# Output biases of four stages: from products with a row of ones to GpSimd additions to the residual rows

## What was changed

The product with the row of ones is left out in all four stages. The bias is loaded into all 128 partitions instead of one, and GpSimd adds it to the 8 chunks of x_tok (128x512 each) in place, as soon as the stage's small inputs are there; a new semaphore counts these additions, and VectorE waits on it before it adds a chunk's product. In multilevel_attention the additions stand behind GpSimd's first two rounds of copies, and VectorE waits for all 8 of them before its first addition.

```diff
@@ -595,18 +595,19 @@
 def project_out(nc, g):
     with Phase(nc, "out") as ph:
         woT = ph.sb("woT", [P, D])
-        bo = ph.sb("bo", [1, D])
+        bo = ph.sb("bo", [P, D])
         slot = ph.sb("slot", [P, 2, MIXED_TILES, D])
         mixT = ph.sb("mixT", [P, 2, CH])
         p_t = [ph.ps(f"t{i}", [P, CH]) for i in range(2)]
         p_y = [ph.ps(f"y{i}", [P, CH]) for i in range(2)]
+        s_bias = ph.sem("bias")
         s_in, s_slot, s_t, s_tc, s_y, s_res = (ph.sem("in"), ph.two("slot"), *(ph.sem(n) for n in ("t", "tc", "y", "res")))
         INS = 2
         with nc.Block() as block:
             @block.sync
             def _(sp):
                 sp.dma_start(woT[:], g.dram["L0_attn_woT"][:, :]).then_inc(s_in, 16)
-                sp.dma_start(bo[:], g.dram["L0_attn_bo_row"][:, :]).then_inc(s_in, 16)
+                sp.dma_start(bo[:], g.dram["L0_attn_bo_row"].rearrange("a d -> (a d)").partition_broadcast(P)).then_inc(s_in, 16)
 
                 rows = g.mixed.rearrange("a (r t) d -> (a r) (t d)", t=D // BIAS_DH)
                 with sp.Fori(0, BATCH) as b:
...
@@ -635,9 +636,15 @@
                         pe.wait_ge(s_res, b * 2)
                         for j in range(MIXED_TILES):
                             at = p_y[u][:, j * P:(j + 1) * P]
-                            pe.matmul(at, mixT[:, u, j * P:(j + 1) * P], woT[:], start=True, stop=False)
-                            mm = pe.matmul(at, g.ones[0:1, :], bo[:], start=False, stop=True)
+                            mm = pe.matmul(at, mixT[:, u, j * P:(j + 1) * P], woT[:], start=True, stop=True)
                         mm.then_inc(s_y, 1)
+
+            @block.gpsimd
+            def _(pool):
+                pool.wait_ge(s_in, 16 * INS)
+                for c in range(NCH):
+                    x = g.x_tok[:, c * 4:(c + 1) * 4, :]
+                    pool.tensor_tensor(x, x, bo[:].unsqueeze(1).to_broadcast([P, 4, D]), ALU.add).then_inc(s_bias, 1)
 
             @block.scalar
             def _(act):
...
@@ -652,6 +659,7 @@
                 with dve.Fori(0, BATCH) as b:
                     for u in range(2):
                         c = b * 2 + u
+                        dve.wait_ge(s_bias, c + 1)
                         dve.wait_ge(s_y, c + 1)
                         x = g.x_tok[:, bass.ds(c * MIXED_TILES, MIXED_TILES), :]
                         dve.tensor_tensor(x, p_y[u][:].rearrange("p (j d) -> p j d", d=D), x, ALU.add).then_inc(s_res, 1)
...
@@ -685,12 +693,13 @@
         w1T = ph.sb("w1T", [P, HID])
         w2T = ph.sb("w2T", [P, HT, D])
         b1 = ph.sb("b1", [P, HT])
-        b2 = ph.sb("b2", [1, D])
+        b2 = ph.sb("b2", [P, D])
         hidden = ph.sb("hidden", [P, 2, HT, CH])
         hid = [ph.ps(f"hid{j}", [P, CH]) for j in range(HT)]
         out = [ph.ps(f"out{i}", [P, CH]) for i in range(2)]
         s_w, s_mag, s_sgn, s_alpha, s_mul = ph.sem("w"), ph.sem("mag"), ph.sem("sgn"), ph.sem("alpha"), ph.sem("mul")
         s_bin, s_turn, s_wT = ph.sem("bin"), ph.sem("turn"), ph.sem("wT")
+        s_bias = ph.sem("bias")
         s_hid, s_gelu = ph.sem("hid"), ph.sem("gelu")
         s_out, s_sum = ph.two("out"), ph.two("sum")
         with nc.Block() as block:
...
@@ -700,8 +709,15 @@
                              g.dram["L0_ffn_w1"].rearrange("(j p) d -> p j d", p=P)).then_inc(s_w, 16)
                 sp.dma_start(w[:, 1, :], g.dram["L0_ffn_w2"][:, :]).then_inc(s_w, 16)
                 sp.dma_start(b1[:], g.dram["L0_ffn_b1T"][:, :]).then_inc(s_w, 16)
-                sp.dma_start(b2[:], g.dram["L0_ffn_b2"].rearrange("(a d) -> a d", a=1)).then_inc(s_w, 16)
+                sp.dma_start(b2[:], g.dram["L0_ffn_b2"].partition_broadcast(P)).then_inc(s_w, 16)
                 ph.clear_before(sp)
+
+            @block.gpsimd
+            def _(pool):
+                pool.wait_ge(s_w, 64)
+                for c in range(NCH):
+                    x = g.x_tok[:, c * 4:(c + 1) * 4, :]
+                    pool.tensor_tensor(x, x, b2[:].unsqueeze(1).to_broadcast([P, 4, D]), ALU.add).then_inc(s_bias, 1)
 
             @block.scalar
             def _(act):
...
@@ -744,6 +760,7 @@
                 dve.tensor_copy(w2T[:].rearrange("p j d -> p (j d)"), hid[1][:]).then_inc(s_wT, 1)
                 with dve.Fori(0, NCH // 2) as it:
                     for s in range(2):
+                        dve.wait_ge(s_bias, it * 2 + (s + 1))
                         dve.wait_ge(s_out[s], it + 1)
                         x = g.x_tok[:, bass.ds((it * 2 + s) * 4, 4), :]
                         dve.tensor_tensor(x, out[s][:].rearrange("p (i d) -> p i d", i=4), x, ALU.add)\
...
@@ -771,10 +788,9 @@
                     pe.wait_ge(s_sum[s], it)
                     for i in range(4):
                         y = out[s][:, i * D:(i + 1) * D]
-                        pe.matmul(y, g.ones[0:1, :], b2[:], start=True, stop=False)
                         for j in range(HT):
                             mm = pe.matmul(y, hidden[:, s, j, i * P:(i + 1) * P], w2T[:, j, :],
-                                           start=False, stop=(j == HT - 1))
+                                           start=(j == 0), stop=(j == HT - 1))
                     mm.then_inc(s_out[s], 1)
 
                 up(0, first=True)
...
@@ -944,13 +960,14 @@
         up_T = ph.sb("up_T", [RANK, UP])
         up_auxT = ph.sb("up_auxT", [UP, D])
         base = ph.sb("base", [P, D])
-        bias = ph.sb("bias", [1, D])
+        bias = ph.sb("bias", [P, D])
         inner = ph.sb("inner", [RANK, D])
         outer = ph.sb("outer", [UP, D])
         weight = ph.sb("weight", [P, D])
         xs = ph.sb("xs", [P, 2, CH])
         p_w = [ph.ps(f"w{i}", [P, D]) for i in range(3)]
         p_y = [ph.ps(f"y{i}", [P, CH]) for i in range(2)]
+        s_bias = ph.sem("bias")
         s_in, s_p, s_w = ph.sem("in"), ph.sem("p"), ph.sem("w")
         s_xs, s_y, s_res = ph.two("xs"), ph.two("y"), ph.two("res")
         with nc.Block() as block:
...
@@ -960,8 +977,15 @@
                                (up_T, g.dram["L2_ffn_up_T"]), (up_auxT, g.dram["L2_ffn_up_auxT"]),
                                (base, g.dram["L2_ffn_WT"])):
                     sp.dma_start(to[:], of[:, :]).then_inc(s_in, 16)
-                sp.dma_start(bias[:], g.dram["L2_ffn_b"].rearrange("(a d) -> a d", a=1)).then_inc(s_in, 16)
+                sp.dma_start(bias[:], g.dram["L2_ffn_b"].partition_broadcast(P)).then_inc(s_in, 16)
                 ph.clear_before(sp)
+
+            @block.gpsimd
+            def _(pool):
+                pool.wait_ge(s_in, 96)
+                for c in range(NCH):
+                    x = g.x_tok[:, c * 4:(c + 1) * 4, :]
+                    pool.tensor_tensor(x, x, bias[:].unsqueeze(1).to_broadcast([P, 4, D]), ALU.add).then_inc(s_bias, 1)
 
             @block.scalar
             def _(act):
...
@@ -985,8 +1009,7 @@
                         pe.wait_ge(s_res[s], it)
                         for i in range(4):
                             y = p_y[s][:, i * D:(i + 1) * D]
-                            pe.matmul(y, g.ones[0:1, :], bias[:], start=True, stop=False)
-                            mm = pe.matmul(y, xs[:, s, i * P:(i + 1) * P], weight[:], start=False, stop=True)
+                            mm = pe.matmul(y, xs[:, s, i * P:(i + 1) * P], weight[:], start=True, stop=True)
                         mm.then_inc(s_y[s], 1)
 
             @block.vector
...
@@ -1314,8 +1339,9 @@
                 for to, of in ((mean_of[:], g.dram["c_mean_of"]), (wv[:], g.dram["L2_attn_wv"]), (maskadd[:], g.dram["c_band64"]),
                                (count[:], g.dram["c_count"]), (present[:], g.dram["c_there_sum"]),
                                (own_there[:].rearrange("p t h e -> p (t h e)"), g.dram["c_there"]),
-                               (wproj[:], g.dram["L2_attn_W_proj"]), (bv[:], g.dram["L2_attn_bv_row"]), (bproj[:], g.dram["L2_attn_bproj"])):
+                               (wproj[:], g.dram["L2_attn_W_proj"]), (bv[:], g.dram["L2_attn_bv_row"]), ):
                     sp.dma_start(to, of[:, :]).then_inc(s_in, 16)
+                sp.dma_start(bproj[:], g.dram["L2_attn_bproj"].rearrange("a d -> (a d)").partition_broadcast(P)).then_inc(s_in, 16)
                 ph.clear_before(sp)
 
             @block.gpsimd
...
@@ -1356,6 +1382,10 @@
                 pool.wait_ge(s_xe, 1)
                 repeat(0, 0, True)
                 repeat(1, 1, False)
+                pool.wait_ge(s_in, INS * 16)
+                for c in range(NCH):
+                    x = g.x_tok[:, c * 4:(c + 1) * 4, :]
+                    pool.tensor_tensor(x, x, bproj[:].unsqueeze(1).to_broadcast([P, 4, D]), ALU.add).then_inc(s_bias, 1)
                 sequences(pool, seq)
 
             @block.tensor
...
@@ -1464,8 +1494,7 @@
 
                 def out_project(t):
                     pe.wait_ge(s_ctc, t + 1)
-                    pe.matmul(p_o[:, D:2 * D], g.ones[0:1, :], bproj[:], start=True, stop=False)
```

(6 more changed lines are left out.)

## The computation

```python
# block 1, attention with a time bias
context = context.transpose(0, 2, 1, 3, 4).reshape(Bb, Tt, D)
return context @ Wo.T + bo
# block 2, FFN with binarized weights
h = jax.nn.gelu(jnp.einsum('bsd,hd->bsh', x, bw1) + b1, approximate=False)
out = jnp.einsum('bsh,dh->bsd', h, bw2) + b2
# block 5, multilevel attention: context @ W_proj + b_proj
# block 6, linear layer with a low-rank update: hidden @ (W + update).T + b
# after each block: x = layernorm(x + block(x))
```

## Where the time went without the edit

| Over the span | busy us | share |
|---|---|---|
| PE (TensorE products) | 6014.5 | 84% |
| DVE (VectorE) | 4915.9 | 69% |
| ACT (ScalarE) | 3471.2 | 49% |
| POOL (GpSimd) | 3045.1 | 43% |

### Its profile

How to read it: one execution, slowest core, us unless ns; L and a number is a source line. 1 busy time by engine, 2 the same in 40 slices (tenths; PEclk the granted TensorE clock), 3 DMA queues, 4 the chain that set the end, 5 groups by cost and what they waited for, 6 DMA issues and landing times. The chain is left out here.

```text
span 7140.7 us, 223931 instructions
## 1 busy us (share of the span) xinstructions
PE 6014.5 (84%) x85514; PEld 3994.5 (56%) x85514; DVE 4915.9 (69%) x8518; ACT 3471.2 (49%) x5724; POOL 3045.1 (43%) x1935
## 2 busy tenths in 40 slices
PE   6999999752997877759987997899799879978995
PEld 4666666531775555536654665566466546655663
DVE  4888888246114554458976896788588768967985
ACT  4888888311333444225543554455355435544552
POOL 0000000000001000138865884788388658847882
PEclk7999999775998998779999999999899999999998
DMA  4000000000000000013332332233233323322332
GB/s 143 18 18 18 18 18 17 16 2 24 0 0 9 2 2 2 5 42 72 74 76 55 73 75 67 64 74 72 61 73 73 76 56 73 74 66 65 74 72 58
DMA packets 383744, 335.75 MB, mean 47 GB/s; under 512 B 176103, under 2 KB 270602, under 8 KB 382218
## 3 DMA queue, kind: packets, MB, share of 16 engines
q1 hardware_dynamic: 383370, 330.53, 18.4%
HBM read 79.39 MB, written 50.34 MB: 18 GB/s over the span
## 5 line engine op out<-in xcount | busy, mean ns | idle before, releaser
L2711 POOL TENSOR_TENSOR loc_rnorm<-loc_floor,minus_half 128x16 f32<-128x16 f32 x384 | 1117.5, 2910 | 277.9 <-DVE loc_floor L2525 256.1
L2385 PE MATMUL loc_p_w<-layer_wqkv,loc_sT 128*128 128x512 f32 x2304 | 1176.7, 620 | 13.6 <-DVE loc_part L2512 13.1
L2703 POOL TENSOR_TENSOR loc_rot<-loc_rot,loc_part 128x512 f32<-128x512 f32 x768 | 969.4, 1282 | 123.6 <-DVE loc_part L2512 123.6
L2510 DVE TENSOR_TENSOR loc_rot<-loc_p_w,layer_table 128x512 f32<-128x512 f32 x768 | 527.8, 687 | 332.8 <-ACT loc_square L2614 289.5
L496 DVE CUSTOM_DVE_ANT_0 att_biased<-att_p_s,time_bias 128x1024 f32<-128x1024 f32 x512 | 625.5, 1222 | 176.4 <-PE att_p_s L428 99.6
L546 ACT ACTIVATE att_probs<-att_biased,att_least 128x1024 f32<-128x1024 f32 x512 | 590.8, 1154 | 180.4 <-DVE att_least L496 170.7
L2614 ACT ACTIVATE loc_square<-loc_p_w 128x512 f32<-128x512 f32 x768 | 436.2, 593 | 491.8 <-PE loc_p_w L2385 491.1
L437 PE MATMUL att_p_t<-ident,att_probs 128*128 128x128 f32 x4096 | 565.4, 276 | 26.5 <-DVE att_pT L504 14.7
L437 PEld LDWEIGHTS att_p_t<-ident,att_probs 128*128 128x128 f32 x4096 | 469.8, 141 | 168.3 <-issue 59.6
L2512 DVE TENSOR_TENSOR loc_part<-loc_p_w,layer_table 128x512 f32<-128x512 f32 x768 | 523.0, 681 | 0.0
L2385 PEld LDWEIGHTS loc_p_w<-layer_wqkv,loc_sT 128*128 128x128 f32 x2304 | 367.3, 193 | 277.9 <-ACT loc_v L2622 121.5
(11 more groups left out here) (412 smaller groups left out, 11924.2 us busy)
## 6 DMA issues: line engine op xcount, KB each, us to landing
loc_vw<-loc_v SPq DMA_DIRECT2D x3060, 64.0 KB, 2.0
layer_rows<-mirror SPq DMA_DIRECT2D x388, 32.0 KB, 1.7
mirror<-x_tok SPq DMA_DIRECT2D x192, 64.0 KB, 1.6
layer_chunk<-mirror SPq DMA_DIRECT2D x96, 128.0 KB, 2.5
mirror<-x_tok SPq DMA_DIRECT2D x48, 256.0 KB, 2.3
layer_wqkv<-in_L_ffn_Wqkv SPq DMA_DIRECT2D x7, 1536.0 KB, 7.9
q_terms<-prj_parts SPq DMA_DIRECT2D x24, 384.0 KB, 3.2
att_q<-q_terms SPq DMA_DIRECT2D x64, 144.0 KB
```

Source lines behind the costliest of these rows:

```text
L2385: pe.matmul(p_w[n % 2][:], sT[:, s, :], wqkv[:, m * CH:(m + 1) * CH], start=True, stop=True).then_inc(s_w, 1)
L2510: dve.tensor_tensor(rot[:, m], x, cos.to_broadcast([P, HH, LOCAL_DH]), ALU.mult)
L2703: pool.tensor_tensor(rot[:, m], rot[:, m], part[:, m], ALU.add).then_inc(s_add, 1)
L2711: pool.tensor_tensor(rnorm[:, half], floor_[:, half], g.minus_half[:, 0:LOCAL_HEADS], ALU.pow).then_inc(s_pow, 1)
```

## Measured

New time over old: 0.9925, so faster.

The changed kernel takes 7090.76 us, median of 4 runs (7087.65 to 7096.69), against 7145.24 us (4 runs) before on the same chip: ratio 0.9925, 95% interval 0.9913 to 0.9938. The profiled execution has a span of 7086.7 us, 54.0 us less than the one before. The table cuts both spans at the first load of each stage (at the VectorE maximum that opens the tiles, for multilevel_attention).

What follows compares the result with a forecast made beforehand. TensorE was taken to bound project_out and lilora. Gains of 31 (lilora), 26 (project_out), 14 (binary_ffn) and 13 us (multilevel_attention), less 9, make 75; with 5 for the clock, 7066 us, between 7040 and 7094.

Steps and rivals of the forecast that it cites:

- TensorE bounds project_out and lilora, and the alternation costs: In both loops TensorE is busy nearly throughout; alternation costs 0.42 us a product; 26 and 31 us gained without ones rows.
- 5 of a possible 15 us for the clock: In project_out and lilora, a clock rise without the ones rows takes off up to 15 us; 5 counted.
- a chunk of four products takes 1.7 us: In project_out and lilora, without the ones rows a chunk falls from 5.8 us to about 1.7 us.
- waits for the slot loads: In project_out the slot load, issued after the transposes, no longer hides behind 11.6 us of products; about 26 us stay.
- 14 us gained and 3 lost: In binary_ffn, 32 ones products at 0.45 us give 14 us; GpSimd's additions beside VectorE's setup lose 3 us.
- Exclusion of VectorE and GpSimd in the setups: GpSimd's additions hold up VectorE's SBUF-to-SBUF setup work: 3 us lost in binary_ffn, 6 us in multilevel_attention.
- multilevel_attention's tiles: The ones product stands before the far scores that the softmax waits for: 32 x 0.4 = 13 us gained.
- The strongest way to slower: VectorE and GpSimd exclude each other throughout, 32 additions (40 us) become critical, later waits swallow TensorE's gain: 7170 us; slower 0.02.

## Looking back

### Why the prediction was right on the time, and where its steps were wrong

The forecast was 7066 us (7040 to 7094), faster; measured were 7090.76 us, a ratio of 0.9925 (0.9913 to 0.9938). The time lies in the range, but the forecast gain of about 80 us was 54.5 us, and one of its terms had the wrong sign. That the sum still held is in part luck: two stages gained more than forecast, while a loss that was not foreseen, 27 to 41 us, hangs on where the program happens to lie. With 124 idle TensorE instructions added ahead of that stage the ratio was 0.9853, which is 7040 us on the first chip, the very edge of the range.

**Main cause.** The gain is made in two short stages, project_out (-35.3 us) and lilora (-34.4 us), where TensorE was busy throughout and a product of one row of ones alternated with each product of 128 rows. Without the one-row products their work and the alternation are gone, and the granted clock rose from 0.50 to 0.98 and 0.87. Another 11.9 us come from binary_ffn. Multilevel_attention gives back 30.1 us: 10.5 us in its setup, where VectorE and GpSimd exclude each other, and 19.6 us in its tiles, where the shorter TensorE program came to lie so that the engine waits for its own instructions (20 waits of 0.95 us and more instead of 3).

**TensorE bounds project_out and lilora, and the alternation costs: right, and short of the truth.** The forecast was 26 and 31 us, with 5 of a possible 15 us for the clock. Measured were 35.3 and 34.4. The step "a chunk of four products takes 1.7 us" was right for the lower clock (two chunks in 3.43 us); at the upper clock, which was counted for a third only, two chunks take 2.05 us. For lilora the runs split the gain. With the one-row products put back there, but the four of a chunk in a row, the stage took 68.0 us against 80.4 alternating, so alternation cost 12.4 us. With 128-row products in their place, in the same number and order, it took 52.2, so that the products had one row cost another 15.8 us. Most of that is the clock: from the first to the last VectorE addition it was 0.50 with the one-row products (28.1 us) and 0.99 without (12.8 us), and twice 12.8 us, an estimate of that run at 0.50, is 25.6 us. Leaving those passes out gave the last 6.2 us (46.0). In project_out the granted clock went from 0.50 to 0.98 as well, but the split was not run there. The forecast took 7 us off project_out's gain for waits for the slot loads, which can no longer hide behind the products. These waits exist but are short: 0.93 and 1.14 us in the last two rounds.

**binary_ffn: right in sum by two errors that cancel.** The forecast was 14 us gained and 3 lost, 11 in all; measured were 11.9. A chunk fell from 9.44 to 7.00 us, 0.61 us for each of its four one-row products and not 0.45, and the loop with them by 19 us. The setup lost 7.1 us from the first load to the first hidden product (13.4 to 20.5 us).

**Exclusion of VectorE and GpSimd in the setups: the mechanism right, its size too small.** 9 us were set down for the two setups of binary_ffn and multilevel_attention (3 and 6); they lost 7.1 and 10.5. While GpSimd made its 8 additions, a 128x16 VectorE operation took 1.32 us instead of 0.23, one for each addition, and a 128x1024 operation on two SBUF inputs 2.17 us instead of 1.22. VectorE's reductions (one SBUF input) beside GpSimd's additions kept their 0.69 us. With the additions moved behind VectorE's setup in binary_ffn and left out in multilevel_attention, 5.6 and 10.0 us came back, and the small operations were at 0.28 and 0.23 us again. With the larger bias load still in that kernel, 1.0 us stayed lost in binary_ffn and 0.5 us in multilevel_attention. The Trainium skill has this in "SBUF — State Buffer", section "Who interferes with whom": the pair of ports that VectorE shares with GpSimd is an exclusive lock, taken by tensor_scalar in its fast mode and, for reads, by an operation with two SBUF inputs. The trace agrees: the one-for-one sequence of 1.32 us operations is what such a lock gives.

**multilevel_attention's tiles: wrong, with the wrong sign.** The step was that the product with ones stands ahead of the products that the softmax waits for, so that 32 of them at 0.4 us give 13 us. Measured were 19.6 us lost. TensorE stood 20 times for 0.95 us or more with no engine to wait for, 35.4 us in all against 3 times and 8.7 us before, and after the one at 2437.77 us it ran at the lower clock for a while (eight passes in 1.97 us instead of 1.09). With 124 idle instructions put in ahead of that stage (as many as the change had taken out ahead of the loop over the tiles), the tiles took 551.2 us and had 3 such waits; against the 572.4 of the kernel before that is 21 us gained, more than the 13 that the step wanted. So the 19.6 us are 21 us won by the shorter work and 41 us lost by its position. The kernel before, with 132 idle instructions put in at the same place, took 599.2 us in the tiles with 17 such waits, though nothing of the change was in it. So neither the products taken out nor GpSimd made the waits; the position of the program did. Its price varies: four profiles of the changed kernel or variants of it with the unshifted position had 578.5, 581.7, 585.5 and 592.0 us, so the position costs 27 to 41 us.

Within a round of the loop the waits mostly come in steps of 492 to 498 recorded TensorE instructions or twice that, as here between two pairs of them in the changed kernel (the windows view: busy time and count of products, then of weight loads; 248 + 248 and 249 + 248):

```profile
2562.85:2579.49 16.64, 12.10 (x248) 8.64 (x248) 9.39 (x21) 7.59 (x13) 0.82 (x3) 1.00 0.01 2
2579.49:2593.97 14.48, 10.60 (x249) 8.10 (x248) 8.53 (x19) 6.22 (x11) 0.83 (x3) 1.00 0.01 2
```

The queue of instructions moves packets of 16 KB (259 packets, 4.24 MB over the span of the changed kernel). The second view, by windows, is the 0.1 us in which the packet ahead of the wait at 2437.77 us began: 164 GB/s for 0.1 us is 16.4 KB.

```profile
q8 instruction: 259, 4.24, 0.3%
```

```profile
2434.84:2434.94 0.10, 0.10 (x22) 0.10 (x15) 0.10 (x1) 0.00 (x0) 0.00 (x0) 1.00 0.89 164
```

The packets' times in the trace show that the waits are waits for instructions: each of the 20 ended 2.35 to 3.11 us after a packet of this queue began and 1.23 to 1.95 us after it had landed.

The Trainium skill, "Runtime: NRT & Kernel Launch", section "Instruction fetch mechanics", says that an engine's program is refilled in blocks of 16 KiB, 256 instructions, and that a taken branch whose target isn't in the current window of two pages forces a fetch before execution can go on. The trace agrees: the packets have 16 KB, about 497 recorded instructions with the unrecorded waits and register operations among them make two such blocks, and a round of the loop begins with a wait of 3.2 to 3.8 us in each profile. It differs in one point, and the measurement decides: the same section of the Trainium skill has the crossing of a border mostly hidden, and here 18 crossings cost 1 to 2.3 us each. Why some borders cost and others don't is not settled. A tile's 64 small products are 256 recorded instructions in 1.9 us, and most waits stand at the end of such a series, where a packet had begun at most 1.6 us before the engine ran dry. But the 248 recorded instructions ahead of the wait that ended at 2504.2 us took 4.4 us, and the wait was still 1.44 us. So dense work is not the whole reason, and what starts a fetch stays open.

**The strongest way to slower** (all additions on the critical path, 7170 us) did not come about: in project_out and lilora GpSimd's 8 additions took 9.9 us beside TensorE's work, and VectorE waited for none of them. The profile puts VectorE's wait of 1.08 us in lilora's second chunk down to GpSimd, but the addition needed there, the second, had ended 4.9 us earlier; VectorE started 0.23 us after the chunk's last product, as in the other chunks (0.15 to 0.23 us). Only in multilevel_attention and binary_ffn did the additions reach the critical path, through the two setups.

### What to carry to other kernels

A product of one row of ones for a bias is not a small product: it takes a whole product's time and breaks the rhythm of the 128-row ones. In lilora, where it alternated with single products, it also kept TensorE at 1.2 GHz (in project_out the clock rose in the same way without it, but no run separates the causes there); in binary_ffn, where four 128-row products stood between two of one row, the granted clock was 1.00. The engine that takes the bias over should start behind the other engine's work from SBUF to SBUF, not beside it. And where a long loop has dense stretches of TensorE instructions, look for waits marked issue inside a series of products and count the instructions between them: if they come at an even distance, try the program shifted by some hundred instructions. Here that was worth 27 to 41 us, where the change itself gave 54.5.

### What the runs showed of the hardware that was not expected

- TensorE, busy 27.9 of 28.1 us with products of one row and of 128 rows in turn, four of each, stayed at a granted clock of 0.50 (1.2 GHz) throughout. With 128-row products in place of the one-row ones it was at 0.99 over the same stretch, which then took 12.8 us.
- Putting 132 idle TensorE instructions in ahead of a loop, with nothing else changed, made the loop 27 us slower; in the changed kernel 124 idle ones made it 27 to 41 us faster. The distance from the start of a round of the loop to its next wait for instructions is 155 recorded instructions in the one position and 23 in the other; the difference is 132, which is 256 less 124.
- A wait for instructions ended 1.23 to 1.95 us after a packet of 16 KB had landed, at each of the 20 waits in the tiles of the changed kernel.
- Stages that no edit had touched differ too. Linear_attention took 172.8 us in the profile before and 175.3 to 176.6 in all others, also in the kernel before shifted only behind that stage; the last block took 3953.6 to 3980.8 us. What makes these differences, chip, execution or position, stays open, so differences of some us between single profiles of this kernel prove nothing by themselves.
